# A mixture-of-experts tail kernel: weight splitting, first small tile and final additions redistributed over the engines

**Profile.** One profiled execution on the slowest core, in us unless ns is written; L12 is line 12 of the kernel. 1 busy time (PEld: TensorE's weight loads), 2 busy tenths in 40 slices (PEclk: granted clock), 3 DMA queues, 4 the chain that ended last, 5 costly groups with the idle time before them and its releaser, 6 DMA issues.

```text
span 941.1 us, 20456 instructions
## 1 busy us (share of the span) xinstructions
PE 872.7 (93%) x5882; PEld 732.2 (78%) x5882; DVE 531.3 (56%) x1367; ACT 537.6 (57%) x1063; POOL 398.6 (42%) x710
## 2 busy tenths in 40 slices
PE   6799999999973589999999999999999999999995
PEld 4577778777842378888888888888888888899995
DVE  2466666666649734536354545444466655677755
ACT  4365656666624646465656556464666666677750
POOL 3122222222217345454543535252555554578840
PEclk9999999999985779999999999999999999999999
DMA  8844454444203196252534243432223333355595
GB/s 286 266 153 151 151 152 153 149 158 162 83 1 134 57 394 221 91 179 91 171 99 146 102 135 112 136 107 74 89 90 107 100 109 102 124 179 162 160 296 192
DMA packets 97977, 137.01 MB, mean 146 GB/s; under 512 B 4066, under 2 KB 62562, under 8 KB 97634
## 3 DMA queue, kind: packets, MB, share of 16 engines
q1 hardware_dynamic: 97890, 136.00, 44.5%
HBM read 123.41 MB, written 8.39 MB: 140 GB/s over the span
## 4 chain that ended last, share of the span: by engine, by line
PE 63%; DVE 4%; issue 2%; ACT 0%; DVEq 0%; ACTq 0%
PE pair L1283 28%; PE pair L1256 27%; PE pair L1290 3%; PE pair L1265 3%; DVE x_rows L1346 1%; DVE bn L861 1%; DVE ret_q L852 1%; PE pair L83 1%; PE pair L749 0%; DVE pool_w L873 0%; DVEq L1056 0%; PE pair L741 0%; ACT ret_q L812 0%; DVE bn L865 0%; DVE x_all L856 0%
## 5 line engine op out<-in xcount | busy, mean ns | idle before, releaser
L1219 DVE TENSOR_TENSOR h_lo<-pair,h_hi 128x512 fp32r<-128x512 f32 (+1 forms) x224 | 132.2, 601 | 230.3 <-ACT pair L1155 226.4
L1045 POOL TENSOR_TENSOR wa_lo<-raw_a,wa_hi 128x1024 fp32r<-128x1024 f32 x54 | 136.9, 2535 | 211.1 <-ACT wa_hi L1127 211.1
L1154 ACT ACTIVATE h_hi<-pair 128x512 fp32r<-128x512 f32 (+1 forms) x224 | 118.6, 529 | 165.4 <-PE pair L1256 164.5
L1283 PE MATMUL pair<-h_hi,wb_hi 128*128 128x512 f32 (+1 forms) x448 | 160.4, 358 | 8.7 <-issue 8.7
L1256 PE MATMUL pair<-x_hi,wa_hi 128*128 128x512 f32 (+1 forms) x448 | 160.2, 357 | 0.0
L1256 PE MATMUL pair<-x_lo,wa_hi 128*128 128x512 f32 (+1 forms) x448 | 159.1, 355 | 0.0
L1283 PE MATMUL pair<-h_lo,wb_hi 128*128 128x512 f32 (+1 forms) x448 | 159.1, 355 | 0.0
L1256 PE MATMUL pair<-x_hi,wa_lo 128*128 128x512 f32 (+1 forms) x448 | 159.0, 355 | 0.0
L1283 PE MATMUL pair<-h_hi,wb_lo 128*128 128x512 f32 (+1 forms) x448 | 159.0, 355 | 0.0
L1155 ACT ACTIVATE pair<-pair 128x512 f32<-128x512 f32 (+1 forms) x224 | 118.0, 527 | 0.0
L1183 DVE SCALAR_TENSOR_TENSOR acc<-pair,slot_w,acc 128x64 f32 x408 | 90.6, 275 | 33.9 <-PE pair L1290 27.2
(11 more groups left out here) (203 smaller groups left out, 1388.6 us busy)
## 6 DMA issues: line engine op xcount, KB each, us to landing
acc<-in_ctx_dram SPq DMA_DIRECT2D x32, 1024.0 KB
raw_a<-in_L_ffn_Wa_dram SPq DMA_DIRECT2D x56, 512.0 KB, 3.6
raw_b<-in_L_ffn_Wb_dram SPq DMA_DIRECT2D x56, 512.0 KB, 3.9
own_a<-in_L_ffn_Wa_dram SPq DMA_DIRECT2D x16, 512.0 KB, 5.7
own_b<-in_L_ffn_Wb_dram SPq DMA_DIRECT2D x16, 512.0 KB, 6.6
x_all<-in_x_dram SPq DMA_DIRECT2D x8, 512.0 KB, 7.0
xnT<-in_ctx_dram SPq DMA_DIRECT2D x32, 128.0 KB
out_dram<-x_all SPq DMA_DIRECT2D x8, 512.0 KB, 3.0
```

The source lines that it names most:

```text
L1045: eng.tensor_tensor(part_of(k, wa_s[q][1], wb_s[q][1]), part_of(k, raw_a, raw_b), part_of(k, wa_s[q][0], wb_s[q][0]).bitcast(F32), ALU.sub ...
L1154: act.activation(h_s[fc % 4][0][:, 0:n], hidden, ACT.Gelu_apprx_tanh).then_inc(gelu_done, 1)
L1219: dve.tensor_tensor(lo, psH[fc % 4][:, 0:size(t) * T], hi.bitcast(F32), ALU.subtract).then_inc(h_lo, 1)
L1283: last = pe.matmul(psZ[r][dc][:, 0:n], wb_s[q][a][:, fc, dc * P:(dc + 1) * P], h_s[fc % 4][b][:, 0:n], start=(fc == 0 and k == 0), stop=(f ...
```

**Timings so far.**

| what | us |
|---|---|
| median of three runs | 944.15 |
| the profiled execution's own time / its span | 943.0 / 941.1 |
| busy in the span: TensorE, VectorE, ScalarE, GpSimd | 872.7, 531.3, 537.6, 398.6 |
| the chain that ended last: share of TensorE | 63% |
| idle TensorE ahead of the down-products (L1283), whole span | 8.7 |
| VectorE's 16 last additions (L1346), from 925.38 | 9.66 |

**Task.**

```python
x = x + xattn(layernorm(x), ctx)            # cross attention, 257 keys per batch
x = x + retention(layernorm(x))             # gated by a decayed running sum
h = layernorm(x)                            # input of the experts
# router: per batch, mean over rows -> tanh layer -> 8 logits -> softmax, top 3, renormalised
w = onehot_top3(softmax(tanh(h.mean(1) @ W1 + b1) @ W2 + b2))
zone = sum(gelu(h @ Wa[e]) @ Wb[e] * w[:, e] for e in range(8))   # Wa: 256x1024, Wb: 1024x256
x = x + (h + zone)
```

**Modification.** Four things are done. In each wide tile GpSimd makes the lo parts 0, 1 and 3 of the next tile's weights in place of 0, 2 and 1, and VectorE makes part 2, in two halves after chunks 6 and 7, in place of part 3 whole after chunk 7. ScalarE swaps the copy of hi part 0 (now after chunk 2) with the copy of the input's hi part (now after chunk 3). In the first small tile ScalarE copies the input's hi part after chunk 2 rather than ahead of chunk 0, and the slot weights (six products on TensorE and one copy on ScalarE) are made inside that tile rather than in the tile after it. Of the sixteen last additions four go to ScalarE (copy out of PSUM) and GpSimd (addition).

```diff
-    def lo_part(eng, w, k):
+    def lo_part(eng, w, k, half=None):
...
+        cut = lambda t: t if half is None else t[:, half * t.shape[1] // 2:(half + 1) * t.shape[1] // 2, :]
...
     def on_pool(pool):
...
-                for k in PARTS[0:3]:
+                for k in (0, 1, 3):
                     lo_part(pool, w + 1, k)
...
     def on_act(act):
...
-        high_x(0)
         for fc in range(FC):
             gelu_own(0, fc)
+            if fc == 2:
+                high_x(0)
+            if fc == 3:
+                route.parts["copy_weights"](act)
             if fc >= 4:
                 high_w(0, PARTS[fc - 4])
-        route.parts["copy_weights"](act)
...
-                if w < len(WIDE) and fc == 2:
+                if w < len(WIDE) and fc == 3:
                     high_x(w)
-                if w < len(WIDE) and 3 <= fc < 7:
-                    high_w(w, PARTS[fc - 3])
+                if w < len(WIDE) and fc in (2, 4, 5, 6):
+                    high_w(w, PARTS[(2, 4, 5, 6).index(fc)])
...
     def on_dve(dve):
...
-                if fc == 7 and w < len(WIDE):
-                    lo_part(dve, w, PARTS[3])
+                if fc >= 6 and w < len(WIDE):
+                    lo_part(dve, w, 2, fc - 6)
...
     def on_pe(pe):
...
-                    if t == 1:
-                        route.parts["slot_weights"](pe)
+                if t == 0 and fc == 2:
+                    route.parts["slot_weights"](pe)
...
 # finish
+    BY_TWO = [k for k in range(2 * STEPS) if k % 4 == 2]
...
     def on_dve(dve):
+        for k in range(2 * STEPS):
+            if k not in BY_TWO:
+                dve.wait_ge(m.x3_back[k // 4], 16)
+                dve.wait_ge(turned, k + 1)
+                dve.tensor_tensor(x3_of(k), bank(k), x3_of(k), ALU.add).then_inc(summed, 1)
...
+    def on_act(act):
+        for n, k in enumerate(BY_TWO):
+            act.wait_ge(turned, k + 1)
+            wait_for(act, summed_too, n - 1)
+            act.activation(held(n), bank(k), ACT.Copy).then_inc(copied, 1)
...
+    def on_pool(pool):
+        for n, k in enumerate(BY_TWO):
+            pool.wait_ge(m.x3_back[k // 4], 16)
+            pool.wait_ge(copied, n + 1)
+            pool.tensor_tensor(x3_of(k), held(n), x3_of(k), ALU.add).then_inc(summed_too, 1)
```

More of the change, by code:

```diff
@@ L1014, in experts @@
                                 "h_lo", "down_done"))
-    m.added = added
+    m.added, m.cols = added, cols
     size = lambda t: SIZE[ORDER[t]]
@@ L1039, in hi_part @@
         copy(part_of(k, wa_s[q][0], wb_s[q][0]), part_of(k, raw_a, raw_b)).then_inc(w_hi[k], 1)
-    def lo_part(eng, w, k):
+    def lo_part(eng, w, k, half=None):
         eng.wait_ge(w_hi[k], w + 1)
         q = w % 2
-        eng.tensor_tensor(part_of(k, wa_s[q][1], wb_s[q][1]), part_of(k, raw_a, raw_b),
-                          part_of(k, wa_s[q][0], wb_s[q][0]).bitcast(F32), ALU.subtract).then_inc(w_lo[k], 1)
+        cut = lambda t: t if half is None else t[:, half * t.shape[1] // 2:(half + 1) * t.shape[1] // 2, :]
+        last = eng.tensor_tensor(cut(part_of(k, wa_s[q][1], wb_s[q][1])), cut(part_of(k, raw_a, raw_b)),
+                                 cut(part_of(k, wa_s[q][0], wb_s[q][0])).bitcast(F32), ALU.subtract)
+        if half != 0:
+            last.then_inc(w_lo[k], 1)
     def plan_of(eng, t):
@@ L1318, in finish @@
     X3_STORES = 8
[L1319 to L1326, removed]
+    turned, summed, copied, summed_too = (sem("f_" + n) for n in ("turned", "summed", "copied", "summed_too"))
+    x3_of = lambda k: m.x3_back_rows[:, k * 2 * D:(k + 1) * 2 * D]
+    bank = lambda k: psum[k % (2 * BUF)][:, :]
+    BY_TWO = [k for k in range(2 * STEPS) if k % 4 == 2]
@@ L1328, in on_pe, with freed @@
+    by_two = lambda k: sum(u < k for u in BY_TWO)
+    held = lambda n: m.cols[:, n % 2, :]
+    def freed(pe, k):
+        if k >= 0:
+            if k in BY_TWO:
+                pe.wait_ge(copied, by_two(k + 1))
+            else:
+                pe.wait_ge(summed, k + 1 - by_two(k + 1))
     def on_pe(pe):
         pe.wait_ge(m.added, PIECES * TILES)
[L1330 to L1337, removed]
@@ L1339, in on_dve @@
-    def on_dve(dve):
[L1340 to L1346, removed]
+        for k in range(2 * STEPS):
+            freed(pe, k - 2 * BUF)
+            for g in range(2):
+                for dc in range(DC):
+                    o, c = g * D + dc * P, PAD + (2 * k + g) * P
+                    last = turn(pe, bank(k)[:, o:o + P], m.acc[:, dc, c:c + P], m.ident[:, :])
+            last.then_inc(turned, 1)
@@ new lines, in on_dve @@
+    def on_dve(dve):
+        for k in range(2 * STEPS):
+            if k not in BY_TWO:
[7 more added lines that the diff above has]
+            act.activation(held(n), bank(k), ACT.Copy).then_inc(copied, 1)
@@ L1348, in on_sp @@
+    def on_pool(pool):
[3 more added lines that the diff above has]
+            pool.tensor_tensor(x3_of(k), held(n), x3_of(k), ALU.add).then_inc(summed_too, 1)
     def on_sp(sp):
         for i in range(STEPS):
-            sp.wait_ge(summed, 2 * i + 2)
-            sp.dma_start(out_v[:, i * G:(i + 1) * G, :], x3_of(i).rearrange("p (g d) -> p g d", d=D)) \
+            sp.wait_ge(summed, 2 * i + 2 - by_two(2 * i + 2))
+            wait_for(sp, summed_too, by_two(2 * i + 2))
+            sp.dma_start(out_v[:, i * G:(i + 1) * G, :],
+                         m.x3_back_rows[:, i * G * D:(i + 1) * G * D].rearrange("p (g d) -> p g d", d=D)) \
```

**Estimate beforehand.** The prediction took TensorE to bound the experts' stage. Gains of 5.5 us (M tiles), 2.5 us (beginning) and 0.2 us (end) sum to 8.2 us, so 936.0 us, with 931.5 to 941.5 holding it 8 times in 10.

**Outcome.** New time over old: 1.0235, so slower.

The changed kernel takes 965.34 us in the median of six runs (963.63 to 970.08), the kernel before, run beside it, 943.66 us. The ratio is 1.0235, with a 95% interval of 1.0206 to 1.0264: slower by about 22 us where 8 us of gain were forecast. The profiled execution took 964.87 us, its span is 962.9 us.

The account below looks back on a forecast made before the run.

Parts of the forecast that it names:

- the claim that the 16-batch tiles show no wait: Experts' stage, 16-batch tiles: TensorE shows no wait through them, so the new order of splitting can bring nothing there.
- The M tiles (8 batches): Waits ahead of down-products: halves begun a chunk earlier fill VectorE's idle time, removing 5.5 of 7.7 us.
- The other way that the prediction named: M tiles: first half delays last lo, quarter reloaded late; 1.2 us lost per tile, about 946.5 us; chance of slower 0.04.
- the other two gains: Gains forecast outside the M tiles: 2.5 us at the beginning and 0.2 us at the end.
- The beginning: First tiles: slot-weight products fill the lost 1.50 us; some 2.5 of 3.8 us gained, weight loads may hold back the rest.
- The end: Last 11 us: DMA engines busy for 0.94; taking four additions from VectorE hurries queued stores, gaining 0.2 us.

**Why the prediction was wrong.**

**The main cause was not in its sum.** The change was forecast to gain 8.2 us and lost 21.7. About 18 us of the loss lie at the six small tiles between the pairs of 16-batch tiles, where GpSimd's gather of the tile's columns now stands behind the lo part of weight quarter 3, whose hi half ScalarE makes only after chunk 6. TensorE waits 1.88 us at each, and at four of them its granted clock is 0.50 for some three microseconds afterwards, which costs 1.71 us more each. With the gather alone moved ahead of that lo part the kernel took 946.79 us, against 965.34: this is shown, not argued.

**The step that failed first** was the claim that the 16-batch tiles show no wait, "so there the new order of splitting can bring nothing". It looked only at gains. A queue without a wait had less than a microsecond to spare: the gather ended 0.73 us ahead of need, and with the exchanged lo parts it ends 1.78 us behind need (at 439.64 us, where TensorE went idle 1.88 us before 439.74). The question to ask was what stands in the queue behind the moved instruction, and when its new neighbour's input is ready.

**The M tiles (8 batches): wrong in sign.** Of their waits of 7.7 us, 5.5 were to go, because two halves of VectorE's lo part would fill its idle time and the next tile's first lo would come half a microsecond earlier. The halves were priced as halves of the whole part's 3.34 us; they took 2.12 and 2.55 us, each ending about 0.5 us behind the subtraction that GpSimd ran beside it. So the wait at the start of a tile stayed at 0.83 us, and none of the 5.5 us came. The loss came on top: the second half ends later than the whole of quarter 2 did when GpSimd made it, so that quarter's reload was issued 0.41 us ahead of the next tile's first down-product, where it had been 3.84. In three of eight tiles ScalarE then waited about 1 us for a weight load, and these three took 3.65 us more; the other five took 12.58 to 12.61 us, as before. The whole stretch went from 125.16 to 128.88 us. With the part whole, after chunk 7, and the gather moved ahead, the same part took 1.22 us, the loads came in time, the waits were 1.0 us, the stretch 118.76 us and the kernel 937.25 us. So the idea that a wait could be taken out of the M tiles was right, and cutting the part in two was what prevented it. That the part then began just between two subtractions of GpSimd was luck. No run held back the reload alone: the share of the two causes is read from the tiles.

The Trainium skill, SBUF — State Buffer, Who interferes with whom, explains the contended lengths by a shared access that whoever issues first holds for the whole instruction; a VectorE instruction with two inputs in SBUF needs it, one with a single such input, outside the two-port modes, does not. The trace agrees: the lo of a chunk, with one input in PSUM, took 0.41 to 0.43 us beside the same subtractions, the weights' lo 1.22 us begun together with one and 3.34 us begun behind one.

**The other way that the prediction named** (the first half holds back the last lo, quarter 2 is reloaded late, 1.2 us lost per M tile, 946.5 us) is what the M tiles showed, nearly in size: 3.7 us lost. But the lateness struck three tiles and not all, and this way put the loss only there, so its total is far from 965.34 us. Its figure does not follow from its terms either: nine times 0.35 us more than 944.15 us is 947.3 us, or 944.6 us with the other two gains.

**The beginning: the mechanism right, the gain lost later.** The slot weights did fall into the lost 1.50 us (they took 1.89 us there, 0.53 longer), and the first wide down-product came 4.08 us sooner. The forecast allowed that the weight loads may hold back the rest, yet counted 2.5 us. But the next wide tile's input was gathered no sooner, at 350.73 us after and 350.56 us before. With the first tile and the shared additions alone the kernel took 944.44 us, ratio 1.0008: TensorE waited 1.85 us in that same wide tile, at half clock behind it, because ScalarE was held for an input that was not there. In the full change it waited 2.29 us, for a weight load, and the clock stayed at 1.00. With the gather moved ahead the stretch from the first small tile to the first M tile was 467.16 us, 1.34 less than in the kernel before (one execution each), about half of the 2.5 us. The DMA share between 346 and 362 us is 0.98 to 1.08.

**The end: nothing to be had, as was said.** 0.2 us were counted; the end took 16.48 us before and 16.76 after. VectorE's busy time in the last 11 us fell from 5.04 to 2.28 us without shortening it, while the DMA share was 0.94 and 0.90; that the stores bound it fits this, and no run tested it.

**What to carry to other kernels.**

When an instruction is exchanged for another one in an engine's queue, look at what follows it in that queue and how much time it had to spare, also in stages whose bottleneck shows no wait: 0.73 us of slack on GpSimd turned into 1.88 us of wait, and the clock nearly doubled that at four of six places. Cutting a VectorE subtraction of two SBUF operands in two doubles the number of GpSimd instructions that it can be caught behind; here the whole one, begun at the seam between two of them, took 1.22 us and the halves 4.67. Ask also which load waits for the buffer that the instruction frees: with a reload issued 3.4 us later, three tiles took 3.65 us more. A gain at the start of a stage is one only if the loads and gathers behind it come sooner as well.

**What was unexpected of the hardware.**

- After the same wait of 1.88 us at six places of one execution, TensorE's granted clock was 0.50 for some three microseconds at four places and stayed 1.00 at two. Nor did the length of a wait sort them elsewhere: it stayed 1.00 behind one of 2.29 us, and fell to 0.50 behind one of 1.85 us in the kernel with the first tile and the additions alone.
- The same VectorE subtraction of 128x1024 took 1.22 us when begun with GpSimd's at 827.34 us, which then took 3.47 us in place of 2.87, and 3.34 us when begun 0.14 us behind GpSimd's of 2.40 us.
